# Attention kernel: engine loops written out in full, prologue and placing of the maxima rearranged, values matmuls in one block of 512 queries a step

## What was changed

On all engines and in all four blocks the hardware loops become Python loops, so that every batch is written out. In the attention, a tile's products with V are 4 matmuls of 512 queries in one place, between the third and the fourth score block, in place of two groups of 4 with 256 queries. The maxima are laid out so that two DMAs place a unit's, in place of four, and they are transposed and copied after tile 4, not 5. In the prologue x is loaded first, the first batch's queries and keys are stored in four groups of heads and each group is loaded back when its own stores are in, and 16 matmuls whose result is not used stand among the first maxima pairs.

```diff
@@ -92,7 +92,7 @@
         TURNS = []
         for tile in range(NT):
             TURNS += [("s", tile * G + h) for h in range(G)]
-            TURNS += {1: [("p", 0)], 3: [("p", 1)], 5: [("n", 0)], 6: [("p", 2)]}.get(tile, [])
+            TURNS += {1: [("p", 0)], 3: [("p", 1)], 4: [("n", 0)], 6: [("p", 2)]}.get(tile, [])
         assert len(TURNS) % len(ring) == 0
         PIECE_TILES = (1, 3, 6)
 
@@ -106,6 +106,7 @@
         projected, piece_copied = sem("projected"), sem("piece_copied")
         part_hi, part_lo = sem("part_hi"), sem("part_lo")
         q_stored, k_stored, z_stored = sem("q_stored"), sem("k_stored"), sem("z_stored")
+        first_stored = [sem(f"first_stored{g}") for g in range(NG)]
         stack_loaded = [sem(f"stack_loaded{g}") for g in range(NG)]
         const_set, ones_loaded, pads_set, v_padded = sem("const_set_a"), sem("ones_loaded"), sem("pads_set"), sem("v_padded")
         max_scored, max_taken, first_done, max_done = sem("max_scored"), sem("max_taken"), sem("first_done"), sem("max_done")
@@ -120,7 +121,7 @@
         def each_batch(eng, body):
 
             body(0, True, False)
-            with eng.Fori(1, B - 1) as b:
+            for b in range(1, B - 1):
                 body(b, False, False)
             body(B - 1, False, True)
 
@@ -145,9 +146,19 @@
                     sp.dma_start(k_scr[n].rearrange("p (a r) s -> p r a s", r=2)[:, r, :, :],
                                  stage[1][:, :, :]).then_inc(k_stored, 16)
 
+            def store_first(o, g):
+                sp.wait_ge(part_lo, o + 1)
+                rows = slice(g * G * HD, (g + 1) * G * HD)
+                for r in range(2):
+                    dst = (q_scr[0, rows, 2 * r:2 * r + 2, :], k_scr[0, rows, :, :].rearrange("p (a r) s -> p r a s", r=2)[:, r, :, :])[o]
+                    sp.dma_start(dst, stage[o][rows, :, :]).then_inc(first_stored[g], 16)
+
             def load_stacks(n, g):
-                sp.wait_ge(q_stored, n * 16 + 16)
-                sp.wait_ge(k_stored, n * 32 + 32)
+                if n == 0:
+                    sp.wait_ge(first_stored[g], 4 * 16)
+                else:
+                    sp.wait_ge(q_stored, n * 16)
+                    sp.wait_ge(k_stored, n * 32)
                 for tiles, src in ((q_st, q_scr), (k_st, k_scr)):
                     four = src[n, g * G * HD:(g + 1) * G * HD, :, :].rearrange("(p e d) j s -> e (d j) p s", p=2, e=2)
                     for e in range(2):
@@ -159,14 +170,14 @@
 
                 g, part = u % UNITS // 2, u % 2
                 sp.wait_ge(max_copied, unit + 1)
-                for h in range(G):
-                    sp.dma_start(q_st[g][64 * (h % 2) + 32:64 * (h % 2) + ROWS, h // 2, part * CH:(part + 1) * CH].bitcast(F32),
-                                 maxT[u % 2][32 * h:32 * h + 2, :]).then_inc(max_placed, 16)
-                    if h == 0 and u == UNITS:
-                        for kept in diff_kept:
-                            sp.wait_ge(kept, b * (UNITS * 8) + UNITS * 8)
+                if u == UNITS:
+                    for kept in diff_kept:
+                        sp.wait_ge(kept, b * (UNITS * 8) + UNITS * 8)
+                for e in range(2):
+                    sp.dma_start(q_st[g][64 * e + 32:64 * e + ROWS, :, part * CH:(part + 1) * CH].bitcast(F32),
+                                 maxT[u % 2][32 * e:32 * e + 4, :]).then_inc(max_placed, 16)
                 sp.dma_start(d_scr[b + u // UNITS, g * G:(g + 1) * G, part * CH:(part + 1) * CH],
-                             maxT[u % 2][2:P:32, :]).then_inc(diff_kept[u % 2], 16)
+                             maxT[u % 2][64:64 + G, :]).then_inc(diff_kept[u % 2], 16)
 
             def keep_output(n, unit, v):
 
@@ -187,9 +198,9 @@
                 sp.wait_ge(den_done, n + 1)
                 sp.dma_start(r_scr.rearrange("b h (a c) -> (b h a) c", c=P)[bass.ds(n * P, P), :], sums[:, :]).then_inc(den_stored, 16)
 
+            load_x(0)
             for tile, src in zip(w, (t["wqT"], t["wkT"], t["wvT"])):
                 sp.dma_start(tile[:, :], src).then_inc(w_loaded, 16)
-            load_x(0)
             sp.wait_ge(const_set, 2)
             for i, tile in enumerate((zeros[0:16, :, :, :].rearrange("p a b c -> p (a b c)"), minus[0:16, :])):
                 sp.dma_start(z_scr[i].rearrange("r a (c s) -> (r a c) s", c=4), tile).then_inc(z_stored, 16)
@@ -197,10 +208,15 @@
             for g in range(NG):
                 for e in range(2):
                     sp.dma_start(k_st[g][64 * e + 32:64 * e + ROWS, :, :].bitcast(F32), z_scr[1]).then_inc(ones_loaded, 16)
-            store_q(0)
-            store_k(0)
+            for o in range(2):
+                store_first(o, 0)
             load_stacks(0, 0)
+            for o in range(2):
+                store_first(o, 1)
             load_stacks(0, 1)
+            for g in (2, 3):
+                for o in range(2):
+                    store_first(o, g)
             place_max(0, 0, 0)
             for dst, src, done in loads:
                 sp.dma_start(dst, src).then_inc(done, 16)
@@ -251,7 +267,9 @@
             def split_piece(n, o):
 
                 pool.wait_ge(piece_copied, n * PIECES + (2 * o + 2))
-                wait(pool, (q_stored, k_stored)[o], n * (16, 32)[o])
+                for g in range(NG if n == 1 else 0):
+                    pool.wait_ge(first_stored[g], 4 * 16)
+                wait(pool, (q_stored, k_stored)[o], (n - 1) * (16, 32)[o])
                 pool.tensor_tensor(stage[o][:, 0, :].bitcast(F32R), raw[:, o, :], zeros[:, 0, 0, 0:1].to_broadcast([P, S]),
                                    ALU.add).then_inc(part_hi, 1)
                 pool.wait_ge(part_hi, n * 2 + (o + 1))
@@ -268,15 +286,16 @@
 
             def split_max(unit, u):
 
-                parts = max_parts[:, :, :].rearrange("p q (h c) -> p h q c", h=G)
-                flat = zeros[:, 0, :, 0:QT]
+                parts = max_parts[:, :, :].rearrange("p q (e r) -> p e q r", r=32)
+                tops = row_max[:, u % 2, :, :].rearrange("p (a e) q -> p e q a", e=2)
+                flat = zeros[:, 0, :, :].rearrange("p e (q a) -> p e q a", a=2)[:, 0:2, :, :]
                 wait(pool, max_turned, unit)
                 pool.wait_ge(max_done, unit + 1)
-                pool.tensor_tensor(parts[:, :, :, 0].bitcast(F32R), row_max[:, u % 2, :, :], flat, ALU.add).then_inc(max_hi, 1)
-                pool.tensor_tensor(parts[:, :, :, 2], first_max[:, u % 2, :, :], row_max[:, u % 2, :, :],
-                                   ALU.subtract).then_inc(max_split, 1)
+                pool.tensor_tensor(parts[:, 0:2, :, 0:2].bitcast(F32R), tops, flat, ALU.add).then_inc(max_hi, 1)
+                pool.tensor_tensor(max_parts[:, :, 64:64 + G].rearrange("p q h -> p h q"), first_max[:, u % 2, :, :],
+                                   row_max[:, u % 2, :, :], ALU.subtract).then_inc(max_split, 1)
                 pool.wait_ge(max_hi, unit + 1)
-                pool.tensor_tensor(parts[:, :, :, 1], row_max[:, u % 2, :, :], parts[:, :, :, 0], ALU.subtract).then_inc(max_split, 1)
+                pool.tensor_tensor(parts[:, 0:2, :, 2:4], tops, parts[:, 0:2, :, 0:2], ALU.subtract).then_inc(max_split, 1)
 
             pad_values(0, 0, 0)
             split_max(0, 0)
@@ -400,7 +419,7 @@
                             act.wait_ge(scored, b * (UNITS * NT * G) + ((u * NT + tile) * G + h + 1))
                             act.activation(prob[:, tile % 2, h, :], ring[bank_of(("s", tile * G + h))][:, :], ACT.Exp,
                                            scale=SCALE0).then_inc(exp_done, 1)
-                        if tile == 5 and not (last and u == UNITS - 1):
+                        if tile == 4 and not (last and u == UNITS - 1):
                             copy_max(unit + 1, u + 1)
                         if tile == 7 and u == 1 and not first:
                             correct(b - 1)
@@ -472,20 +491,18 @@
                 pe.matmul(ring[bank_of(turn)][:, :], k_st[g][rows, h // 2, tile * P:(tile + 1) * P],
                           q_st[g][rows, h // 2, part * CH:(part + 1) * CH], start=True, stop=True).then_inc(scored, 1)
 
-            def values(b, unit, u, tile, half):
+            def values(b, unit, u, tile):
 
                 g = u % UNITS // 2
-                cols = slice(half * (CH // 2), (half + 1) * (CH // 2))
-                if tile == 0 and half == 0:
+                if tile == 0:
                     wait(pe, acc_copied, unit)
                     if u % 2 == 0:
                         pe.wait_ge(v_padded, b * NG + (g + 1))
                 pe.wait_ge(exp_done, b * (UNITS * NT * G) + ((u * NT + tile) * G + G))
                 for h in range(G):
-                    mm = pe.matmul(acc[32 * h:32 * h + 32, cols], v_pad[g % 2][:, tile, h, :], prob[:, tile % 2, h, cols],
-                                   start=(tile == 0 and half == 0), stop=(tile == NT - 1 and half == 1), skip_group_check=True)
-                if half == 1:
```

(29 more changed lines are left out.)

## The computation

```python
def _flash_attn(Q, K, V):            # (8, 16, 1024, 8), key blocks of 64
    def body(carry, kv):
        out, m, l = carry
        K_blk, V_blk = kv
        scores = jnp.einsum('bhqd,bhkd->bhqk', Q, K_blk) * SCALE
        m_new = jnp.maximum(m, scores.max(axis=-1, keepdims=True))
        corr = jnp.exp(m - m_new)
        exp_scores = jnp.exp(scores - m_new)
        chunk_sum = exp_scores.sum(axis=-1, keepdims=True)
        l_new = chunk_sum * corr + chunk_sum
        out_new = out * corr + jnp.einsum('bhqk,bhkd->bhqd', exp_scores, V_blk)
        return ((out_new, m_new, l_new), None)
    (out, m, l), _ = jax.lax.scan(body, (out0, m0, l0), (Kb, Vb))
    return out / l

x = _layernorm(x + _L0_attn_ref(...))   # the attention above, 16 heads
x = _layernorm(x + _L0_ffn_ref(...))    # gated MLP, hidden 512
x = _layernorm(x + _L1_attn_ref(...))   # one causal head
x = _layernorm(x + _L1_ffn_ref(...))    # soft mixture of 16 experts
```

## Baseline

| | |
|---|---|
| time, median of 3 runs (lowest, highest) | 2854.7 us (2835.78, 2955.92) |
| profiled execution, time and span | 2858.65 us, 2856.9 us |
| busy share of the span: TensorE, VectorE, ScalarE, GpSimd | 91%, 64%, 55%, 10% |
| mean granted TensorE clock | 0.907 |
| granted clock in the five windows 428:499, 642:714, 856:928, 1071:1142, 1285:1356 us | 0.73, 0.69, 0.58, 0.66, 0.59 |
| matmul records in the same five windows | 482, 460, 400, 448, 406 |
| granted clock in the first two windows, 0:71 and 71:142 us | 0.62, 0.54 |

### One profiled run, no edit

The page is one execution under the profiler, slowest core; times in us unless marked ns, Lnnn a source line. Parts: engine busy times, 40 slices in busy tenths (PEclk is TensorE's granted clock), DMA queues, the critical chain, the costliest instruction groups (busy, mean ns, idle before and its releaser), DMA issues. The chain is left out here.

```text
span 2856.9 us, 51130 instructions
## 1 busy us (share of the span) xinstructions
PE 2609.8 (91%) x17032; PEld 1241.3 (43%) x17032; DVE 1836.8 (64%) x3016; ACT 1557.4 (55%) x2929; POOL 296.7 (10%) x449
## 2 busy tenths in 40 slices
PE   4999999999999999999999979999999989885776
PEld 2333333333333333333333325545555447663665
DVE  4588886886885886885889812223322227766676
ACT  1577776775775775775777842222222224443453
POOL 0000100100100100100100000111100000003332
PEclk6599997996995996995999979999999989997998
DMA  3221211211301301311210010000000000000001
GB/s 122 78 80 43 82 36 29 81 35 30 96 21 29 95 21 29 96 24 34 87 37 24 5 50 23 22 22 22 11 22 11 0 1 1 1 1 1 16 15 30
DMA packets 54344, 104.44 MB, mean 37 GB/s; under 512 B 8256, under 2 KB 29920, under 8 KB 51936
## 3 DMA queue, kind: packets, MB, share of 16 engines
q1 hardware_dynamic: 54128, 101.52, 12.1%
HBM read 56.90 MB, written 43.55 MB: 35 GB/s over the span
## 5 line engine op out<-in xcount | busy, mean ns | idle before, releaser
L401 ACT ACTIVATE prob<-bank 128x512 f32<-128x512 f32 x2048 | 1096.9, 595 | 402.0 <-PE bank L472 391.4
L305 DVE TENSOR_REDUCE blk_max<-max_ps 128x2 f32<-128x1024 f32 x512 | 627.0, 1225 | 270.6 <-PE max_ps L462 262.3
L485 PE MATMUL bank<-prob,v_pad 128*32 128x256 f32 x8192 | 719.2, 426 | 34.6 <-DVE oT L325 34.4
L462 PE MATMUL max_ps<-k_stack,q_stack 34*128 34x512 f32 x2048 | 676.6, 517 | 29.1 <-DMA q_stack<-z_scr 18.6
L472 PE MATMUL bank<-q_stack,k_stack 34*128 34x512 f32 x2048 | 666.3, 462 | 31.5 <-issue 11.8
L308 DVE TENSOR_REDUCE blk_max<-max_ps 128x16 f32<-128x1024 f32 x512 | 623.9, 1219 | 46.2 <-PE max_ps L462 41.8
L472 PEld LDWEIGHTS bank<-q_stack,k_stack 34*128 34x128 f32 x2048 | 300.7, 203 | 303.4 <-ACT prob L401 163.6
L462 PEld LDWEIGHTS max_ps<-k_stack,q_stack 34*128 34x128 f32 x2048 | 256.6, 202 | 276.2 <-issue 250.0
L485 PEld LDWEIGHTS bank<-prob,v_pad 128*32 128x32 f32 x8192 | 167.7, 112 | 421.9 <-issue 227.2
L705 DVE SCALAR_TENSOR_TENSOR gated<-ring,w_s,silu 128x512 f32<-128x512 f32 x64 | 46.9, 749 | 354.2 <-ACT silu L762 266.5
L752 ACT ACTIVATE hid<-ring,w_g 128x512 f32<-128x512 f32 x128 | 88.0, 687 | 302.6 <-PE ring L819 302.4
(11 more groups left out here) (177 smaller groups left out, 2152.0 us busy)
## 6 DMA issues: line engine op xcount, KB each, us to landing
q_scr<-X SPq DMA_DIRECT2D x8, 2048.0 KB, 6.9
k_scr<-X SPq DMA_DIRECT2D x16, 1024.0 KB, 9.2
q_stack<-q_scr SPq DMA_DIRECT2D x64, 256.0 KB
k_stack<-k_scr SPq DMA_DIRECT2D x64, 256.0 KB
X<-in_xT SPq DMA_DIRECT2D x8, 512.0 KB, 5.3
q_stack<-maxT SPq DMA_DIRECT2D x256, 4.0 KB
o_scr<-oT SPq DMA_DIRECT2D x256, 16.0 KB
inv<-r_scr SPq DMA_DIRECT2D x16, 256.0 KB, 3.2
```

Source lines behind the costliest of these rows:

```text
L305: dve.tensor_reduce(blk_max[:, u % 2, heads, q, 0], max_ps[half][:, :].rearrange("p (e k) -> p e k", e=2), AX_X, ALU.max).then_inc(max_tak ...
L401: act.activation(prob[:, tile % 2, h, :], ring[bank_of(("s", tile * G + h))][:, :], ACT.Exp, scale=SCALE0).then_inc(exp_done, 1)
L462: mm = pe.matmul(max_ps[half][:, e * CH:(e + 1) * CH], q_st[g][rows, pair, q0:q0 + P], k_st[g][rows, pair, half * CH:(half + 1) * CH], sta ...
L485: mm = pe.matmul(acc[32 * h:32 * h + 32, cols], v_pad[g % 2][:, tile, h, :], prob[:, tile % 2, h, cols], start=(tile == 0 and half == 0), ...
```

## Measured

New time over old: 0.953, so faster.

The changed kernel took 2716.0 us (median of 4 runs, 2713.3 to 2719.8; mean 2716.3). The ratio of the means is 0.953, with a 95% interval of 0.947 to 0.959: faster by 135 us. The forecast was 2680 us, with a range of 2600 to 2755 us.

A forecast was written before the change was run, and what follows sets the result against it. TensorE was taken to set the attention's pace, with VectorE's reductions close behind. Savings of 105 (loop), 36 (values block), 25 (prologue) and 8 us (other loops) sum to 174 us, giving 2680 us, range 2600 to 2755.

The forecast's parts named there:

- the hardware loop's back edge on TensorE: Attention loop: five jumps back idle TensorE 2.57 us and halve its clock; writing the loop out regains 105 us.
- the block of 512 queries: Attention values: one block pays start and drain once, 0.1 to 0.15 us a tile; half is kept, 36 us.
- the next limit: Attention: VectorE, with two reductions of 1.22 us a tile plus copies and row maxima, becomes the limit, halving the block's saving.
- The prologue: Before the attention: the 18.6 us wait for the first stack shrinks and the clock may return earlier, 25 us.
- The other blocks: Blocks other than the attention: their loops give 8 us.
- The way to the other side: Attention: TensorE, waiting for VectorE every tile, repeatedly falls to half clock, losing about 180 us: 2860 us; slower by over 2% 0.02.
- 25.5 matmul records a tile: Attention at full clock: about 25.5 TensorE records a tile with transposes and projections, so a tile takes near 2.8 us.

## Afterwards

### Why the prediction was right, and which of its terms failed

**Main cause: the hardware loop's back edge on TensorE.** At each of the five jumps back TensorE stood idle for 2.2 to 2.6 us with no releaser, and its granted clock fell from 2.4 to 1.2 GHz for some 45 to 75 us, by the trace's record of the clock (at one of them the windows of 10 us from 670 to 710 us are at 0.50). With nothing changed but the attention's loop written out, the kernel went from 2851 to 2726 us (means), which is 125 of the 135 us that the whole change gave. The forecast put 105 us on this, from the records that the five slow windows lacked. The mechanism was right, the term somewhat small: in the traces, batches 1 to 6 alone became 122 us shorter with that one edit (1217.1 to 1094.7 us).

**It is the idle time, not the loop, that costs.** A loop put back on TensorE alone brought a wait without a releaser back at each of its jumps. Five stops of 2.9 us made by a wait for GpSimd, in a kernel without loops whose step has two values blocks of 256 queries, brought the clock down each time and cost 107 us in batches 1 to 6. Of the 122 us, the gaps themselves are 11.8 us; nearly all the rest is work done at half clock. The five falls last 273 us in all, and a unit without extra work takes 35.7 us at half clock and 22.3 at full. The Trainium skill's page "Runtime: NRT & Kernel Launch", section "Instruction fetch mechanics", says that a taken branch whose target is not in the fetched window must wait for its code. The stops without a releaser agree with that, but no row here shows the fetch itself. The Trainium skill's page "TensorE: Matmul & The Clock Gate", section "HAM oscillation — how this bites in real kernels", describes a matmul loop whose wait in every pass sends the clock down each time; the trace agrees, with five falls for five back edges, after waits of 2.2 to 2.6 us.

**The term that failed: the block of 512 queries.** It was to save 36 us, on the view that TensorE's time a tile falls and that VectorE becomes the limit and takes half of that away. With the block put back into two halves the kernel took 2713.3 us (2693 to 2729) against 2716.0: the block is worth nothing that can be measured. The failed step is the next limit: it was not VectorE. TensorE's time for values did fall, from twice 0.57 to 1.00 us a tile, as estimated. But while one block of 1.00 us runs no score block is made; ScalarE idles 0.57 us behind it, and later score blocks wait for ScalarE to empty one of the three banks. The list of waits (us in all, times, longest) shows it. In batches 1 to 6 of the changed kernel the weight loads of score blocks waited 484 us for ScalarE (most of it beside running matmuls), and TensorE's matmuls waited 46 us for ScalarE and 3 us for VectorE:

```profile
PEld bank L491 <- ACT prob L420: 483.7, 637, 0.9
...
PE bank L491 <- ACT prob L420: 45.7, 108, 0.5
PE max_ps L481 <- DVE blk_max L327: 3.4, 6, 0.6
```

With two halves the weight loads waited 104 us for it, and the matmuls are not listed as waiting for it:

```profile
PEld bank L491 <- ACT prob L420: 103.6, 241, 0.8
```

A unit without extra work stayed at 22.2 us, from 22.3. Counted in batches 1 to 6 from the start of one matmul to the start of the next, values take 77 us less than with two halves and all other matmuls 81 us more. The waits of 46 us are part of these 81; that the banks are behind all of them is read from the two traces and was not tested. Nor was it tried whether more banks, or another order of the four score blocks, would free the saving.

**The price of the block at the end.** Batch 7 took 167.0 us against 151.6 with two halves, since the clock fell in the last units, at 1496 us, though no wait of TensorE in the 15 us before was longer than 0.64 us. In sum the profiled execution with two halves was 20 us shorter than that of the changed kernel (2691.2 and 2711.6 us of span), though over all runs the two overlap.

**The prologue.** 25 us were forecast, from a shorter wait for the first stack and an earlier return of the clock. The first copy of the accumulator came 18.7 us earlier and batch 0 was 13.9 us shorter, 32.6 us in all. Of these, 6.5 us came already with the loop alone written out and the old prologue, so some 26 us go with the new one. The wait for the stack fell from 18.6 to 12.4 us, and the clock was at 1.00 from 55 us on, not from 137. In the two changed kernels that were looped or stopped on TensorE, the clock fell again at 64 us, and the first copy came at 98.6 and 98.4 us in place of 85.0: most of the earlier start hangs on the clock. How much of the gain is due to the 16 extra matmuls, the split stores or the earlier load of x was not separated.

**The other blocks.** 8 us were forecast for their loops, and the part behind the attention is 8.6 us shorter. With the attention's loop alone written out it was 2.5 us shorter already, which leaves some 6 us for these loops; they were not tested by themselves.

**How the sum came out.** 2680 us were forecast and 2716.0 measured. By the traces the loop gave 122 us in place of 105, the block lost about 20 in place of gaining 36, the prologue gave about 26 for 25 and the other loops about 6 for 8. That the time still lies in the range is in part luck, since the two large errors have opposite signs. The 25.5 matmul records a tile that the forecast named are 24.9 by the counts of batches 1 to 6; no term hangs on it.

**The way to the other side.** The forecast named a clock that falls again and again in the new step, at 2860 us. It was to come from waits for VectorE in every tile. It did not happen to the changed kernel before its last units, and the waits are for ScalarE; but the danger was real. With five stops put in, the changed step stayed at half clock for 362 and 700 us at a time, and the kernel took 3225 and 3284 us, slower than the one before. The same stops in the step with two halves gave 2804 and 2833 us. So the order of the step decides how long the clock stays down after a stop. What a microsecond at half clock costs is nearly the same in each (stretches by the trace's record of the clock): without the gaps themselves 93 us for 246 us at half clock with two halves, 403 for 1062 with one block, 111 for 273 in the kernel before, about 0.4 us each. In these runs the block of 512 is harmless only with the loop written out.

### What to carry to other kernels

Look in the rows of the granted clock for falls that come once a loop pass, and count what the slow windows lack: here stops of 2 to 3 us cost from 7 times their length (107 us for 14.4) to 36 times (415 us for 11.4). Work saved on the busiest engine pays only if the engines that it feeds keep their input meanwhile; where two short blocks become one long one, ask which buffer runs empty while it runs. And a change that costs nothing at the full clock may still make it harder to get the clock back, so test it with a stop put in.

### What was not expected of the hardware

After the same kind of stop, the step with two values blocks had its full clock back within some 60 us, and TensorE was busy throughout before that (50.00 of 50 us). The step with one block of 512 stayed at half for 698 us at a stretch, in which TensorE was busy 683.17 us and had short waits for ScalarE. Both do the same score and values products. Why the second is not given the full clock is not settled by these runs. In the two runs where the changed step was stopped or looped, the clock was also down in much of batch 0, ahead of any stop (263.3 and 234.7 us, where the changed kernel has 182.6 us); what started that is open.

The stop at a jump was not the same everywhere: 2.2 to 2.6 us in the kernel before; with the loop on TensorE alone 4.85 and 4.60 us at the two jumps that met the full clock, and 0.28 to 0.52 us at the three that met the half clock. Why is open.
